# The second Hadamard read by token, then row: layout of z1, z2 and the quantised rows in an attention plus ternary-MLP kernel

## The chip, the cores and the metric

The kernel runs on the 8 cores of one Trainium2 chip. Each core takes one half (1024 tokens) of one of four sequences, and all cores run the same program. A core has TensorE (the 128x128 matmul array; PE in the profile, with PEld for the loads of its stationary operand), VectorE (DVE), ScalarE (ACT), GpSimd (POOL) and SyncE (SP, which only issues transfers here). The metric is the device time of the slowest core in microseconds (us).

## The reference, cut to what matters

```
xn = layernorm(x)
s  = attention(xn, ...)                       # 16 heads, one shared key and value, layernorm after Wout
gate, up = bitlinear(xn, w_gate), bitlinear(xn, w_up)     # I = 8192 columns
inter    = silu(gate) * up
z    = fwht(inter)                            # Walsh-Hadamard transform over the 8192 columns
zq   = clip(round(z * 128 / max|z|), -128, 127)           # per token; max over all 8192 columns
down = zq @ ternary(w_down).T                 # 8192 -> 2048, scaled back per token
out  = x + s * silu(down)
```

Weights are ternary (-1, 0, 1 times one scale). The transform of length 8192 is made as a product of two: a Hadamard matrix of 128 across partitions (the first, in the middle stage) and one of 64 over the 64 slabs of 128 columns (the second, in the last stage). The per-token maximum needs all 8192 values of a token before any can be quantised.

## The kernel before, in words

There are three stages. The first (to about 780 us) is the layernorm, attention and its output product. The second (to about 1664 us) makes gate, up, their product and the first Hadamard for 64 slabs, and stores the result z1 to DRAM as a high and a low bf16 part. The third, the only one that the change touches, goes through 8 windows of 128 tokens (`NW = 8`). In each window there are 8 groups (`NG = 8`) of 8 rows (`QG = 8`): a group is 8 slabs of 128 rows for 128 tokens, 1024 values on each partition. Group number m = 8 w + g.

The path of one group through the third stage:

- SyncE loads z1 of the group into `z1r[:, m % 3]` (L500), laid out [row q, high or low part h, token t]: 8 x 2 x 128 bf16 values. The ring has three places, and a load waits until the second Hadamard of group m - 3 is done.
- `second` (L765 to L774) makes the second Hadamard on TensorE: two halves `hb`, each into a PSUM bank `pzw[hb]` of 512 f32, each half the sum of two 128x512 matmuls (high part, low part) with the same stationary `sh64`. A half is 4 rows of 128 tokens. The moving operand is read in runs of 128 neighbouring bf16 values.
- ScalarE copies each half to `z2[:, g, :]` (`z_evict`, L1465).
- `zmax` (L1127 to L1139) takes the absolute maximum over the 8 rows for each token on VectorE (L1131 for the first group of a window, L1134 for the others, with L1135 to merge). z2 lies by row, then token, so the 8 values of one maximum are 512 bytes apart.
- When the window is complete, `max_to_tokens` and `scale_to_rows` bring the maximum across partitions on TensorE (`pq`), and `scales` works out the scale.
- `quant` multiplies z2 by the scale of each token, read from PSUM (L1155), and rounds (L1156). ScalarE writes the result as bf16 into `y2T[:, m % 9]` (`t_evict`, L1456).
- `down` (L784 to L803) makes 8 x 4 = 32 matmuls of 128x512 for a group: for each row k the stationary operand is the 128 tokens of `y2T[:, m % NY, k, :]`, the moving one a row of ternary weights in fp8 (`wd8k`, `wd8` or `wd8e`), into the four banks of `pd`. Every matmul has its own load of the stationary operand. The last window goes quarter by quarter (`down_by_quarter`).
- ScalarE takes silu (L1444), VectorE multiplies and adds (L1161, L1163), GpSimd stores.

The order on TensorE is written out in the loop at the end of the tensor program: the groups of window w + 1 go through `second` between the half groups of `down` of window w, in window 0 from its sixth half on, in window 1 from its third on, later from the start, one of them ahead of the first half. `silus` of window w must be done before `down` of window w + 1 overwrites `pd`.

Of the kernel before, what the change touches and what calls it, by code (L numbers as in the profile page):

```python
# [9 lines left out]
BF16 = mybir.dt.bfloat16  # L10
I32 = mybir.dt.int32
F8 = mybir.dt.float8e4
AF = mybir.ActivationFunctionType
# [16 lines left out]
NW, NG, QG = 8, 8, 8  # L30
NY = 9
# [21 lines left out]
def build_program():  # L53
# [28 lines left out]
    with es:  # L82
        def sbt(nm, shp, dt, st=es):
            return st.enter_context(nc.sbuf_tensor(nm, shp, dt))
# [4 lines left out]
        def pst(nm, shp, dt, st=es):  # L89
            return st.enter_context(nc.psum_tensor(nm, shp, dt))  # L90

        def sem(nm):
            return es.enter_context(nc.semaphore(nm))
# [7 lines left out]
        sh64 = sbt("sh64", [128, 128], BF16)  # L101
# [31 lines left out]
        ph = ExitStack()  # L133
# [87 lines left out]
        ph = ExitStack()  # L221
# [9 lines left out]
        sil = sbt("sil", [128, 3, 512], F32, ph)  # L231
        z1r = sbt("z1r", [128, 3, QG, 2, 128], BF16, ph)
        z2 = sbt("z2", [128, NG, 1024], F32, ph)
        y2T = sbt("y2T", [128, NY, QG, 128], BF16, ph)
        zmx = sbt("zmx", [128, 128], F32, ph)
        zmg = sbt("zmg", [128, 128], F32, ph)
        ph.close()
# [1 line left out]
        pd = pst("pd", [128, 2048], F32, pp)  # L239
        pzw = [pst(f"pzw{i}", [128, 512], F32, pp) for i in range(2)]  # L240
        pq = [pst(f"pq{i}", [128, 512], F32, pp) for i in range(2)]
# [30 lines left out]
        z2_mm, z2_ev, z_q, z_s2 = sem("z2_mm"), sem("z2_ev"), sem("z_q"), sem("z_s2")  # L272
# [287 lines left out]
        def tensor_prog(tensor):  # L560
            def mm(out, w, x, start, stop, skip=False):
                return tensor.matmul(out, w, x, start=start, stop=stop, skip_group_check=skip)  # L562
# [149 lines left out]
            for t8 in range(TT):  # L712
# [4 lines left out]
                for c in range(DC):  # L717
                    for n in (1, 2, 3, 0) if t8 == TT - 1 and c == 0 else range(4):
                        if c == 0 and t8 >= 2:
                            tensor.wait_ge(w_ev, 4 * (t8 - 2) + n + 1)  # L720
                        if t8 == TT - 1 and c == 0 and n == 0:
                            tensor.wait_ge(m_thr, 1)
                        t = mm(pwo[t8 % 2][:, n * 512:(n + 1) * 512], qhT[:, c, t8 * 128:(t8 + 1) * 128],
                               wout[:, c, n * 512:(n + 1) * 512], c == 0, c == DC - 1)
# [41 lines left out]
            def second(w, g):  # L766
                m = w * NG + g
                tensor.wait_ge(ld_z1[m % 3], 16 * (m // 3 + 1))
                for hb in range(2):
                    if m:  # L770
                        tensor.wait_ge(z2_ev, 2 * (m - 1) + hb + 1)
                    ps = pzw[hb][:, :].rearrange("p (q t) -> p q t", q=4)
                    mm(ps, sh64[:], z1r[:, m % 3, 4 * hb:4 * hb + 4, 0, :], True, False)
                    mm(ps, sh64[:], z1r[:, m % 3, 4 * hb:4 * hb + 4, 1, :], False, True).then_inc(z2_mm, 1)  # L774

            def max_to_tokens(w):
                tensor.wait_ge(zm_rdy, w + 1)
# [6 lines left out]
            def down(w, g, half):  # L784
                if half == 0:
                    tensor.wait_ge(t_ev, w * NG + g + 1)
                    if w == 0 and GLATE <= g < NG - 1:
                        tensor.wait_ge(wl_q, 8 * (g - GLATE) + 8)
                    elif w == 0 and g >= GRES:
                        tensor.wait_ge(ld_wd8[g], 16)  # L790
                ks = range(4 * half, 4 * half + 4)
                by_bank = (g, half) in ((0, 0), (NG - 1, 1))
                for k, n in [(k, n) for n in range(4) for k in ks] if by_bank else [(k, n) for k in ks for n in range(4)]:
                    q = g * QG + k
                    wrow = wd8k[:, q, :] if q < NRES else wd8[:, q - NRES, :] if q < AC - QG else wd8e[:, q - AC + QG, :]
                    if q == 0 and w:
                        tensor.wait_ge(d_silu, 4 * (w - 1) + n + 1)
                    t = mm(pd[:, n * 512:(n + 1) * 512], y2T[:, (w * NG + g) % NY, k, :], wrow[:, n * 512:(n + 1) * 512],
                           q == 0, q == AC - 1)
                    if q == AC - 1:  # L800
                        t.then_inc(d_mm, 1)
                if half == 1 and g < NG - 1:
                    t.then_inc(d_use, 1)  # L803

            def down_by_quarter(w):
                for n in range(4):
                    tensor.wait_ge(d_silu, 4 * (w - 1) + n + 1)
                    for q in range(AC):
                        g, k = q // QG, q % QG
                        if n == 0 and k == 0:  # L810
                            tensor.wait_ge(t_ev, w * NG + g + 1)
                        wrow = wd8k[:, q, :] if q < NRES else wd8[:, q - NRES, :] if q < AC - QG else wd8e[:, q - AC + QG, :]
                        t = mm(pd[:, n * 512:(n + 1) * 512], y2T[:, (w * NG + g) % NY, k, :],
                               wrow[:, n * 512:(n + 1) * 512], q == 0, q == AC - 1)
                    t.then_inc(d_mm, 1)

            for g in range(NG):
                second(0, g)
            max_to_tokens(0)
            scale_to_rows(0)  # L820
            for w in range(NW - 1):
                late = 6 if w == 0 else 3 if w == 1 else 0
                if w + 1 < NW and late == 0:
                    second(w + 1, 0)
                for s in range(2 * NG):
                    down(w, s // 2, s % 2)
                    if w + 1 < NW:
                        if 0 <= s + 1 - late < NG:
                            second(w + 1, s + 1 - late)
                        if s == 8 + late - late // 6:  # L830
                            max_to_tokens(w + 1)
                        if s == 9 + late - late // 6:
                            scale_to_rows(w + 1)
            down_by_quarter(NW - 1)

        def vector_prog(vector):
            vq = Seq(vsem)

            def after(n):
                vector.wait_ge(vsem, n)  # L840
# [147 lines left out]
            for h in range(H):  # L988
# [7 lines left out]
                for b in range(3):  # L996
                    nq = 3 if b < 2 else 2
                    ps = pav[b][:, 0:nq * 129].rearrange("p (q e) -> p q e", e=129)
# [37 lines left out]
            for t in range(TT):  # L1036
                p = t % 2
# [3 lines left out]
                for c in range(4):  # L1041
                    n = vq.at(vector.bn_stats(stats6[:, p, c, :], pwo[p][:, c * 512:(c + 1) * 512]))
# [83 lines left out]

            def zmax(w, g):  # L1127
                vector.wait_ge(z2_ev, 2 * (w * NG + g) + 2)
                rows = z2[:, g, :].rearrange("p (q t) -> p t q", q=QG)
                if g == 0:  # L1130
                    vq.at(vector.tensor_reduce(zmx[:], rows, AX.X, ALU.max, apply_absolute_value=True))  # L1131
                else:
                    after(vq.n)
                    after(vq.at(vector.tensor_reduce(zmg[:], rows, AX.X, ALU.max, apply_absolute_value=True)))  # L1134
                    t = vector.tensor_max(zmx[:], zmx[:], zmg[:])  # L1135
                    if g == NG - 1:
                        t.then_inc(zm_rdy, 1)
                    else:
                        vq.at(t)  # L1139
# [10 lines left out]
                vector.wait_ge(zs_mm, w + 1)  # L1150

            def quant(w, g):
                rows = z2[:, g, :].rearrange("p (q t) -> p q t", q=QG)
                scale = pq[w % 2][:, 128:256].rearrange("p (o t) -> p o t", o=1).broadcast_to([128, QG, 128])
                after(vq.at(vector.tensor_mul(rows, rows, scale)))  # L1155
                vector.tensor_scalar(z2[:, g, :], z2[:, g, :], 127.0, MAGIC, ALU.min, ALU.add).then_inc(z_q, 1)  # L1156

# [7 lines left out]
            def ternary_late(i):  # L1165
                vector.wait_ge(wl_sgn, i + 1)
                vector.scalar_tensor_tensor(wd8[:, 8 * GLATE - NRES + i, :], wdr[:, i % 3, :], thrB[:, 2:3], wsl[:],
                                            ALU.is_gt, ALU.min, saturate=False).then_inc(wl_q, 1)

            zmax(0, 0)  # L1170
            zmax(0, 1)
            zmax(0, 2)
            zmax(0, 3)
            zmax(0, 4)
# [3 lines left out]
            ternary_late(0)  # L1178
            scales(0)
            quant(0, 0)  # L1180
            quant(0, 1)
            ternary_late(1)
            quant(0, 2)
            ternary_late(2)
            quant(0, 3)
# [40 lines left out]
        def scalar_prog(scalar):  # L1226
# [117 lines left out]
            for n in range(H * TA):  # L1344
                scalar.wait_ge(s_mm, n + 1)
                if n >= 8:
                    m = n - 8
# [25 lines left out]
            for t in range(TT):  # L1373
                p = t % 2
# [72 lines left out]
            def t_evict(w, g):  # L1447
                m = w * NG + g
                scalar.wait_ge(z_q, m + 1)
                if m >= NY:  # L1450
                    used = m - NY
                    if used % NG == NG - 1:
                        scalar.wait_ge(d_mm, 4 * (used // NG + 1))
                    else:
                        scalar.wait_ge(d_use, (NG - 1) * (used // NG) + used % NG + 1)
                scalar.activation(y2T[:, m % NY, :, :], z2[:, g, :].rearrange("p (q t) -> p q t", q=QG), AF.Identity,  # L1456
                                  bias=nmag[:, 0:1]).then_inc(t_ev, 1)

            def z_evict(w, g):
# [21 lines left out]
            z_evict(0, 7)  # L1481
            sign_late(1)
            t_evict(0, 0)
            t_evict(0, 1)
            sign_late(2)
            t_evict(0, 2)
            sign_late(3)
            t_evict(0, 3)
# [93 lines left out]
```

## Time and profile before

| | |
|---|---|
| time, median of 3 runs | 2257.14 us (2255.81 to 2259.79) |
| the profiled execution: its own time | 2252.84 us |
| its span on the slowest core (core 5) | 2251.3 us |
| spans of the 8 cores | 2230.9 to 2251.3 us |
| PE busy | 2038.4 us, 91% |
| PE weight loads (beside matmuls) | 1003.8 us, 45% |
| DVE busy | 1479.4 us, 66% |
| ACT busy | 1364.6 us, 61% |

The profile shows one core, the slowest. Busy times are the union of an engine's instructions, so overlapping matmuls are not counted twice. The mean length of one matmul includes the way through the array; the pace of a stream is the difference of starts, or the busy time divided by the count. PEclk is the granted clock of TensorE as a share of full speed: 1.00 is 2.4 GHz, and a stretch below it was in part at 1.2 GHz.

### The profile page before, as it was taken

The page shows a single profiled execution, that of the slowest core. Times are in us where ns is not written, and L with a number is a line of the kernel's source. Part 1 is how long each engine was busy: PE and PEld are TensorE (multiplying, and loading weights), DVE is VectorE, ACT ScalarE, POOL GpSimd, SP SyncE. Part 2 cuts the span into 40 slices and gives each one's busy share as a digit, 9 for nine tenths or more (in the row PEclk, how much of TensorE's full clock was granted, in tenths as well). Part 3 has the DMA queues.
Part 4 walks back from the last instruction along what each step waited for, and adds up shares of the span by engine and source line. Part 5 has one row for each costly group of instructions (what it writes and reads, how often), then busy time and mean ns, then how long its engine had stood idle before and what let it go on. Part 6 is the DMA issues. An engine that isn't in the chain of part 4 may idle for free.

```text
span 2251.3 us, 32448 instructions; the slowest of 8 cores (2230.9 to 2251.3 us)
## 1 busy us (share of the span) xinstructions
PE 2038.4 (91%) x11204; PEld 1003.8 (45%) x11204; DVE 1479.4 (66%) x1426; ACT 1364.6 (61%) x1349; POOL 63.3 (3%) x119
## 2 busy tenths in 40 slices
PE   3488979999998999999999999999956898999997
PEld 2354446666443444444444444444422343444443
DVE  7875566667235666666669988888847566665651
ACT  5766589999675777677767666666624233333320
POOL 0000000000000000000000000000000011110111
PEclk8699989999999999999999999999987999999998
DMA  7997889997795999899968879899948444443322
GB/s 206 270 285 208 252 258 279 282 296 280 260 338 183 334 332 333 307 320 326 319 235 267 273 265 322 307 308 305 305 145 296 127 127 131 131 114 107 109 59 72
DMA packets 147840, 544.40 MB, mean 242 GB/s; under 512 B 11232, under 2 KB 76896, under 8 KB 95328
## 3 DMA queue, kind: packets, MB, share of 16 engines
q1 hardware_dynamic: 137264, 487.80, 65.1%
q0 software_dynamic: 10416, 54.53, 10.2%
q8 instruction: 93, 1.52, 0.3%
q14 instruction: 67, 0.55, 0.1%
HBM read 501.39 MB, written 58.72 MB: 249 GB/s over the span
## 4 chain that ended last, share of the span: by engine, by line
PE 63%; DMA 13%; DVE 9%; ACT 7%; issue 6%; SPq 1%; DVEq 0%; ACTq 0%; POOL 0%; POOLq 0%
PE pd L562 18%; PE pu L562 14%; PE pg L562 13%; DMA wdraw<-WdT 4%; PE psS L562 4%; DMA wraw<-WuT 4%; PE pav L562 4%; ACT attnU L1352 4%; PE qp L562 3%; PE pzw L562 2%; PE pz L562 2%; DMA z1r<-z_scr 2%; PE pwo L562 1%; DMA xt<-x_own 1%; DVE wd8s L1090 1%
## 5 line engine op out<-in xcount | busy, mean ns | idle before, releaser
L562 PE MATMUL pg<-iaT,wt 128*128 128x512 bf16 x2048 | 452.5, 379 | 1.7 <-DVE gs L1106 1.4
L562 PE MATMUL pu<-iaT,wt 128*128 128x512 bf16 x2048 | 453.6, 380 | 0.0
L1018 DVE SCALAR_TENSOR_TENSOR wt<-wraw,thrB,wsg 128x2048 fp8e4<-128x2048 f32 x128 | 295.9, 2348 | 35.7 <-ACT wsg L1363 35.3
L562 PEld LDWEIGHTS pg<-iaT,wt 128*128 128x128 fp8e4 x2048 | 200.3, 98 | 243.8 <-issue 2.8
L562 PEld LDWEIGHTS pu<-iaT,wt 128*128 128x128 fp8e4 x2048 | 200.8, 98 | 242.4 <-issue 1.9
L1352 ACT ACTIVATE attnU<-psS,ksc 128x1024 bf16<-128x1024 f32 x256 | 263.3, 1113 | 9.7 <-PE psS L562 7.7
L1363 ACT ACTIVATE wsg<-wraw,thrB 128x2048 bf16<-128x2048 f32 x128 | 250.0, 1994 | 14.5 <-DMA wraw<-WuT 11.2
L562 PE MATMUL pd<-wd,y2T 128*128 128x512 fp8e4 x1024 | 229.6, 382 | 0.0
L1398 ACT CAST yhi<-yv 128x1024 bf16<-128x1024 f32 x64 | 66.9, 1045 | 211.8 <-DVE yv L1119 211.8
L562 PE MATMUL pd<-wd8k,y2T 128*128 128x512 fp8e4 x768 | 178.3, 389 | 14.5 <-ACT sil L1444 11.0
L1465 ACT COPY z<-pzw 128x512 f32<-128x512 f32 x128 | 69.3, 588 | 188.6 <-PE pzw L562 188.4
L562 PE MATMUL psS<-qhT,khT 128*128 128x512 bf16 x512 | 154.3, 383 | 18.0 <-ACT attnU L1352 14.5
L938 DVE TENSOR_REDUCE wabs<-wraw 128x1 f32<-128x2048 f32 x72 | 162.0, 2279 | 11.4 <-DMA wraw<-WuT 7.1
L1134 DVE TENSOR_REDUCE zmg<-z 128x128 f32<-128x1024 f32 x56 | 106.0, 1892 | 79.9 <-ACT z L1465 78.5
L562 PEld LDWEIGHTS pav<-vT,attnU 128*128 128x128 bf16 x2048 | 134.1, 98 | 50.6 <-issue 2.5
L562 PEld LDWEIGHTS pd<-wd,y2T 128*128 128x128 bf16 x1024 | 100.8, 98 | 120.1 <-issue 3.5
L562 PE MATMUL pav<-vT,attnU 128*128 128x129 bf16 x2048 | 153.2, 220 | 0.5 <-ACT attnU L1352 0.4
L1456 ACT ACTIVATE y2T<-z,nmag 128x1024 bf16<-128x1024 f32 x64 | 73.5, 1149 | 127.9 <-DVE z L1156 123.2
L1078 DVE TENSOR_TENSOR z1st<-pz,z1st 128x1024 bf16<-128x1024 f32 x64 | 78.4, 1225 | 109.8 <-ACT z1st L1404 109.1
L562 PEld LDWEIGHTS pd<-wd8k,y2T 128*128 128x128 bf16 x768 | 76.4, 100 | 110.3 <-issue 24.1
L1425 ACT ACTIVATE wdsg<-wdraw,thrB 128x2048 bf16<-128x2048 f32 x50 | 99.1, 1993 | 38.8 <-DMA wdraw<-WdT 34.2
L562 PE MATMUL qp<-wq,xaT 128*128 128x512 bf16 x512 | 117.9, 384 | 0.5 <-DVE aivB L913 0.5
(151 smaller groups left out, 2291.0 us busy)
## 6 DMA issues: line engine op xcount, KB each, us to landing
wraw<-WgT SPq DMA_DIRECT2D x126, 1024.0 KB, 10.6
wraw<-WuT SPq DMA_DIRECT2D x126, 1024.0 KB, 11.7
wdraw<-WdT SPq DMA_DIRECT2D x101, 1024.0 KB, 11.8
z_scr<-z1st SPq DMA_DIRECT2D x64, 512.0 KB, 8.2
z1r<-z_scr SPq DMA_DIRECT2D x64, 512.0 KB, 5.4
xt<-x_own SPq DMA_DIRECT2D x8, 1024.0 KB, 10.9
wq<-WqG POOLq DMA_DIRECT2D x4, 2048.0 KB, 20.3
xt<-x_oth SPq DMA_DIRECT2D x8, 1024.0 KB, 7.9
```

What stands on the lines that cost most here:

```text
L562: return tensor.matmul(out, w, x, start=start, stop=stop, skip_group_check=skip)
L938: vector.tensor_reduce(slab_out(k), wraw[:, k % 4, :], AX.X, ALU.add, apply_absolute_value=True).then_inc(m_dve, 1)
L1018: vector.scalar_tensor_tensor((wt0, wt1)[oc % 2][:, mi, :, :], wraw[:, sl, :], thrB[:, mi:mi + 1], (wsg0, wsg1 if oc else wsg0)[mi][:], AL ...
L1078: vector.tensor_sub(z1st[:, oc % 2, :, 1, :], pzw3, z1st[:, oc % 2, :, 0, :]).then_inc(z_lo, 1)
L1090: vector.scalar_tensor_tensor(wd8s[:, s % 2, :] if s >= 0 else wd8k[:, ternary_slabs[j], :], wd_tile(k), thrB[:, 2:3], wdsg[:, j % 2, :], ...
L1134: after(vq.at(vector.tensor_reduce(zmg[:], rows, AX.X, ALU.max, apply_absolute_value=True)))
L1352: scalar.activation(attnU[:, n % 8, :], psS[n % 2][:, :], AF.Exp, scale=ksc[:, n % TA:n % TA + 1]).then_inc(s_exp, 1)
L1363: scalar.activation((wsg0, wsg1 if oc else wsg0)[mi][:], wraw[:, sl, :], AF.Sign, bias=thrB[:, mi:mi + 1]).then_inc(w_sgn, 1)
L1398: scalar.copy(yhi[:, oc % 2, :], yv[:]).then_inc(y_hi, 1)
L1425: scalar.activation(wdsg[:, j % 2, :], wd_tile(k), AF.Sign, bias=thrB[:, 2:3]).then_inc(wd_sgn, 1)
L1456: scalar.activation(y2T[:, m % NY, :, :], z2[:, g, :].rearrange("p (q t) -> p q t", q=QG), AF.Identity, bias=nmag[:, 0:1]).then_inc(t_ev, 1)
L1465: scalar.copy(z2[:, g, hb * 512:(hb + 1) * 512], pzw[hb][:, :]).then_inc(z2_ev, 1)
```

## The change

The three tiles get the token outside and the row inside.

- `second` splits a group by tokens and no more by rows: half `hb` is the 64 tokens from 64 hb on, all 8 rows. The output of a half is [64 tokens, 8 rows], dense in PSUM. The moving operand is read in that order from the unchanged `z1r`: neighbouring elements are one row apart, 256 bf16 values or 512 bytes, and after 8 of them the read goes on by one token (2 bytes). The number and size of the matmuls stay.
- z2 then lies as [token, row]. `zmax` reads the 8 values of a token side by side; `quant` reads z2 straight and the scale with each value repeated 8 times; both halves are still waited for.
- `y2T` is [token, row], written straight by ScalarE; `down` takes row k of it as stationary operand, which is now 128 values at a step of 8 elements (16 bytes).

Each engine's instructions stand in the same order as before, with the same waits and the same counts.

```diff
-        y2T = sbt("y2T", [128, NY, QG, 128], BF16, ph)
+        y2T = sbt("y2T", [128, NY, 128, QG], BF16, ph)
...
-                    ps = pzw[hb][:, :].rearrange("p (q t) -> p q t", q=4)
-                    mm(ps, sh64[:], z1r[:, m % 3, 4 * hb:4 * hb + 4, 0, :], True, False)
-                    mm(ps, sh64[:], z1r[:, m % 3, 4 * hb:4 * hb + 4, 1, :], False, True).then_inc(z2_mm, 1)
+                    ps = pzw[hb][:, :].rearrange("p (t q) -> p t q", q=QG)
+                    z1 = z1r[:, m % 3, :, :, 64 * hb:64 * hb + 64].rearrange("p q h t -> p h t q")
+                    mm(ps, sh64[:], z1[:, 0, :, :], True, False)
+                    mm(ps, sh64[:], z1[:, 1, :, :], False, True).then_inc(z2_mm, 1)
...
-                    t = mm(pd[:, n * 512:(n + 1) * 512], y2T[:, (w * NG + g) % NY, k, :], wrow[:, n * 512:(n + 1) * 512],
+                    t = mm(pd[:, n * 512:(n + 1) * 512], y2T[:, (w * NG + g) % NY, :, k], wrow[:, n * 512:(n + 1) * 512],
...
-                rows = z2[:, g, :].rearrange("p (q t) -> p t q", q=QG)
+                rows = z2[:, g, :].rearrange("p (t q) -> p t q", q=QG)
...
-                rows = z2[:, g, :].rearrange("p (q t) -> p q t", q=QG)
-                scale = pq[w % 2][:, 128:256].rearrange("p (o t) -> p o t", o=1).broadcast_to([128, QG, 128])
+                rows = z2[:, g, :].rearrange("p (t q) -> p t q", q=QG)
+                scale = pq[w % 2][:, 128:256].rearrange("p (t o) -> p t o", o=1).broadcast_to([128, 128, QG])
...
-                scalar.activation(y2T[:, m % NY, :, :], z2[:, g, :].rearrange("p (q t) -> p q t", q=QG), AF.Identity,
+                scalar.activation(y2T[:, m % NY, :, :], z2[:, g, :].rearrange("p (t q) -> p t q", q=QG), AF.Identity,
```

`down_by_quarter` changes its stationary operand in the same way.

## Rows read from the trace of the kernel before

**Rows 1.** Windows view: busy us per engine (x instructions), PEclk, DMA share, GB/s

```profile
1662.00:1664.20 2.20, 1.69 (x4) 0.41 (x4) 0.21 (x1) 0.00 (x0) 0.00 (x0) 0.65 0.00 0
1930.86:1993.46 62.60, 62.60 (x293) 28.76 (x292) 38.47 (x48) 20.51 (x29) 6.41 (x12) 1.00 0.43 118
```

**Rows 2.** Timeline of PE, part of window 3: start, us, instructions [idle before]

```profile
1930.86 1.03 PE L562 MATMUL pzw<-z1r,sh 128*128 128x512 bf16 x4
1931.73 3.62 PE L562 MATMUL pd<-wd8k,y2T 128*128 128x512 fp8e4 x16
1935.18 1.03 PE L562 MATMUL pzw<-z1r,sh 128*128 128x512 bf16 x4
```

**Rows 3.** Timeline of PE, where it waits in the third stage

```profile
1747.06 1.08 PE L562 MATMUL pzw<-z1r,sh 128*128 128x512 bf16 x4 [4.09 <-ACT z L1465]
...
1769.20 1.86 PE L562 MATMUL pzw<-z1r,sh 128*128 128x512 bf16 x4 [2.97 <-DMA z1r<-z_scr]
...
1795.70 12.21 PE L562 MATMUL pd<-wd8k,y2T 128*128 128x512 fp8e4 x48 [4.55 <-ACT sil L1444]
...
1859.99 1.03 PE L562 MATMUL pzw<-z1r,sh 128*128 128x512 bf16 x4
...
1867.44 5.30 PE L562 MATMUL pd<-wd8k,y2T 128*128 128x512 fp8e4 x16 [6.43 <-ACT sil L1444]
```

**Rows 4.** Groups by line, whole span, DVE: busy us, mean ns

```profile
L938 DVE TENSOR_REDUCE wabs<-wraw 128x1 f32<-128x2048 f32 x72 | 162.0, 2279 | 11.4 <-DMA wraw<-WuT 7.1 <-DMA wraw<-WgT 4.1
L1134 DVE TENSOR_REDUCE zmg<-z 128x128 f32<-128x1024 f32 x56 | 106.0, 1892 | 79.9 <-ACT z L1465 78.5 <-DVE zmx L1135 0.2
L1155 DVE TENSOR_TENSOR z<-z,pq 128x1024 f32<-128x1024 f32 x64 | 77.8, 1215 | 13.6 <-PE pq L562 13.6
L1005 DVE TENSOR_TENSOR oh<-pav,avr 128x384 bf16<-128x384 f32 x32 | 17.9, 558 | 5.3 <-DVE avr L1002 4.8
L1143 DVE TENSOR_REDUCE zm<-pq 128x1 f32<-128x128 f32 x8 | 2.3, 291 | 24.3 <-PE pq L562 24.3
```

**Rows 5.** Timeline, end of the opening of the third stage

```profile
1702.40 1.02 PE L562 MATMUL pzw<-z1r,sh 128*128 128x512 bf16 x4 [2.67 <-DMA z1r<-z_scr]
1703.08 1.07 ACT L1465 COPY z<-pzw 128x512 f32<-128x512 f32 x2 [1.65 <-PE pzw L562]
...
1704.33 1.87 DVE L1134 TENSOR_REDUCE zmg<-z 128x128 f32<-128x1024 f32 x1 [0.40 <-ACT z L1465]
1706.30 0.29 DVE L1135 TENSOR_TENSOR zmx<-zmx,zmg 128x128 f32<-128x128 f32 x1
1706.51 2.35 DVE L1167 SCALAR_TENSOR_TENSOR wd<-wdr,thrB,wsl 128x2048 fp8e4<-128x2048 f32 x1
1708.77 0.28 DVE L1143 TENSOR_REDUCE zm<-pq 128x1 f32<-128x128 f32 x1
```

**Rows 6.** Timeline of PE and PEld at the end of stage two, low clock

```profile
1662.68 0.62 PE L562 MATMUL pz<-ylo,sh 128*128 128x512 bf16 x1
1663.10 0.63 PE L562 MATMUL pz<-yhi,sh 128*128 128x512 bf16 x1
...
1663.10 0.15 PEld L562 LDWEIGHTS pz<-ylo,sh 128*128 128x128 bf16 x1 [0.28 <-issue]
```

**Rows 7.** Groups by line, third stage from 1700 us, weight loads of down

```profile
L562 PEld LDWEIGHTS pd<-wd,y2T 128*128 128x128 bf16 x1024 | 100.8, 98 | 120.1 <-issue 3.5
L562 PEld LDWEIGHTS pd<-wd8k,y2T 128*128 128x128 bf16 x768 | 76.4, 100 | 110.3 <-issue 24.1
L562 PEld LDWEIGHTS pd<-wd8e,y2T 128*128 128x128 bf16 x256 | 25.0, 98 | 29.8
```

**Rows 8.** Timeline of PE in attention: eight short matmuls, each with its load

```profile
522.43 0.62 PE L562 MATMUL pav<-vT,attnU 128*128 128x129 bf16 x8
522.88 0.59 PE L562 MATMUL psS<-qhT,khT 128*128 128x512 bf16 x2
```

More of the change, by code:

```diff
@@ L812, in down_by_quarter @@
                         wrow = wd8k[:, q, :] if q < NRES else wd8[:, q - NRES, :] if q < AC - QG else wd8e[:, q - AC + QG, :]
-                        t = mm(pd[:, n * 512:(n + 1) * 512], y2T[:, (w * NG + g) % NY, k, :],
+                        t = mm(pd[:, n * 512:(n + 1) * 512], y2T[:, (w * NG + g) % NY, :, k],
                                wrow[:, n * 512:(n + 1) * 512], q == 0, q == AC - 1)
```

## The prediction

> **What bounds the kernel now.** I read three views in turn. The windows view says what the third stage is limited by: in window 3 TensorE is busy for 62.60 of 62.60 us at the full clock, VectorE for 38.5 us and ScalarE for 20.5 us [rows 1]. The timeline of TensorE shows how these are filled: four matmuls of the second Hadamard (pzw) start at 1930.86 us, sixteen of down (pd) at 1931.73, the next four at 1935.18 [rows 2]. So four take 0.87 us and sixteen 3.45 us: 0.216 us each, whichever it is, with no gap. A window is 8 groups of 4 and 256 of down. Once down runs, the places where TensorE waits over 1 us are few: 4.09, 2.97, 4.55 and 6.43 us, in the first two windows and at the start of the third [rows 3]. VectorE's work is therefore free in nearly all of the stage, and every nanosecond added to a matmul there is paid in full. The change alters no instruction's place and no wait, only how five kinds of instruction address memory, so I cost each of these.
>
> **VectorE, the maximum.** The group view prices it. A reduction over 2048 neighbouring f32 values takes 2279 ns, one over 128 takes 291 ns [rows 4]: 1988 / 1920 = 1.035 ns a value and 158 ns fixed. The zmax reduction, whose values are 512 bytes apart, takes 1892 ns for 1024 [rows 4]: (1892 - 158) / 1024 = 1.69 ns a value. Read side by side it should take 158 + 1060 = 1218 ns, 0.67 us less. Over 64 reductions that is 43 us of VectorE, but it is worth something only where TensorE waits for a maximum. That is once: before the first window of down nothing else can run, and the chain there is last group of pzw, ScalarE's copy, the reduction at 1704.33, the merge, a ternary step, then the scale at 1708.77 [rows 5]. One reduction stands in it: 0.7 us. The 4.09 us wait is for ScalarE, the 2.97 for a transfer, the 4.55 and 6.43 for silu, which stands behind quant and the copies into y2T [rows 3]; quant starts when TensorE has delivered the scale, at a fixed place in its order. What is late in place of the reduction is nothing: 0.7 us is the gain.
>
> **VectorE's scale, ScalarE's copies.** Quant takes 1215 ns for 1024 values [rows 4], (1215 - 158) / 1024 = 1.03 ns each. It now repeats each scale 8 times; a multiply in attention that repeats one value 128 times takes 558 ns for 384, 1.04 ns each [rows 4]. Same pace: 0. If it did cost something (the 1.69 ns pace would add 0.67 us), the idle VectorE of a window, 24 us, covers 8 of them; only two or three stand before down in the first windows, 2 us at most. The copies from PSUM to z2 and from z2 to y2T read and write straight on both sides before and after: 0.
>
> **TensorE, the moving operand of the second Hadamard.** Before, it came in runs of 128 neighbouring values; now each value lies 512 bytes from the last. The trace has no matmul that reads so. Low bound: no cost, 0.216 us per matmul. High bound: the pace of VectorE's read with the same step, 1.69 ns a value [rows 4], times 512 = 867 ns. Between them lies the same row read as a ratio: the step made VectorE 1.69 / 1.035 = 1.64 times slower, which would be 353 ns here. A third figure is the pace of one column per tick of the lower clock: at the end of stage two, matmuls of the same shape start 0.42 us apart [rows 6] at a granted clock of 0.65 [rows 1], 0.83 ns a column, 427 ns in all. I take 427 ns: it is near the ratio of the nearest row and needs no more than that two values no longer come with one access. It adds 211 ns to each.
>
> How many are on the path? 64 groups of 4. Eight are the first window's, which mostly wait for loads and copies; of these only the last counts, and its four (1.02 us [rows 5]) grow by 0.8 us. Of the other 56, the group before the 4.09 us wait, two before the 2.97 us wait and the one at 1859.99 before the 6.43 us wait disappear in these waits [rows 3]. That leaves 52 groups x 4 x 0.211 = 43.9 us. The copies that follow have 42 us of ScalarE's idle in a window, and the loads of z1 wait for pzw only three groups back, so neither comes last.
>
> The Trainium skill (Advanced Engine Details and Errata, SBUF Cachelines) says that a line in SBUF is 16 bytes and that an engine needs at least two hits on one line to hide the access. By that rule both z1r at 512 bytes and y2T at 16 bytes lose, and one hit instead of two would be half the pace; the trace agrees for VectorE in sign (1.69 against 1.035 ns) and shows nothing for TensorE.
>
> **TensorE, the stationary operand of down.** 2048 loads now read at a step of 16 bytes. A load lasts 98 to 100 ns [rows 7] at full clock and 150 ns at the low one [rows 6]: the difference fits 128 columns at one per array cycle (53 and 107 ns) and some 44 ns fixed. In attention 8 matmuls of 129 columns with their loads take 522.43 to 522.88 us [rows 8], 56 ns each, so the fixed part is hidden too. Under a down matmul a load thus has 216 ns for 53 ns of reading: it may grow fourfold unseen. Low bound: 0. High bound: 1.69 ns a column is 217 ns, and with the 44 ns no longer hidden 261 ns, 45 ns too long, x 2048 = 92 us. At twice the old pace, as I take for the moving read, it is 107 + 44 = 151 ns: nothing. I take 0.
>
> The Trainium skill (TensorE: Matmul & The Clock Gate, Weight-path perf modes) allows fast weight loads a column step of up to 1,024 elements. By that rule the step of 8 costs nothing, by the cacheline rule above a load doubles; in both the sum stays as it is, but the first speaks for this zero and against the rival on loads below.
>
> **Sum.** 43.9 + 0.8 - 0.7 = 44.0 us. On the profiled execution's own 2252.8 us (span 2251.3 and 1.5 around it) that is 2296.8 us. That execution is 4.3 us below the median of the runs, 2257.1, so I put the median after at 2301 us.
>
> **The rivals.**
>
> - The step is free for TensorE: not slower. For it: the dense stream asks for only 2 bytes per 0.42 ns, and 98 ns loads beside it do not slow it [rows 2, 7], so there is some room on the reading side. Against it: VectorE's read with the very same step is 1.64 times slower. Then only the 0.7 us is left, 2256 us. It decides as long as a moving read takes under 216 ns, that is 0.42 ns a value. For a gain beyond 0.2% (4.5 us, about what a measurement of this kernel can tell from no change) there would have to be a second place where TensorE waits for the maximum, and the trace has none.
> - The access time is a property of the memory and not of the engine: 867 ns. For it: 1.69 ns is no whole multiple of VectorE's dense pace of 1.035 ns, which looks like a limit from outside the engine. Against it: TensorE's dense pace, 0.42 ns, is 2.5 times VectorE's, so its path should be wider. It gives 52 x 4 x 0.651 = 135 us, plus 2.6 us in the last group of the opening and 2 us for the three groups before, which outlast the load that covers them, less 0.7: +139, 2396 us.
> - The loads of down outgrow their cover: 261 ns against 216. It adds up to 92 us to the forecast: 2393 us (to the case before, 2488). For it: four times as long is exactly the 1.69 ns pace. Against it: it needs both that pace and the fixed part unhidden, which rows 8 contradict for dense loads. It shows first in the last window, where no pzw runs.
>
> **How the numbers follow.** Forecast (twice as long moving reads, loads hidden) 0.36, own range 2285 to 2320; free step 0.26; 867 ns with hidden loads 0.24; loads unhidden 0.14. The range of 2250 to 2420 holds the first three and a part of the last. Faster by over 0.2% only inside the free case: 0.04; within 0.2%: 0.22; slower: 0.74.
>
> **What would show it.** Right: pzw matmuls start 0.43 us apart and those of down still 0.216; window 3 grows from 62.6 by 32 x 0.211 = 6.8 to about 69.4 us; zmg near 1.22 us mean; loads of down up to 200 ns with TensorE still gapless; the last window's 256 matmuls unchanged (256 x 0.216 = 55.3 us); the waits of [rows 3] shorter. Wrong: pzw at 0.216 (free), pzw near 0.87 (memory's pace), down's starts further apart than 0.216 (loads), or a zmg that stays at 1.9 us, which would mean that its price is the 128 short sums and not the step.

## The result: 6.3% slower

The changed kernel takes 2405.1 us (median of 4 runs, 2401.27 to 2406.65) against 2258.07 us for the kernel before (median of 4 runs, 2255.81 to 2259.79). The ratio is 1.0634, with a 95% interval of 1.0597 to 1.067. The forecast was 2301 us in a range of 2250 to 2420: the direction and the place were right, the size was not. The loss is 147 us where the sum said 44. The nearest of the recorded times is that of the second rival, the one in which the access time belongs to the memory (2396 us). In several of the runs below some executions showed a lower granted clock on one die or on both and took longer; the times and ratios given are those of the other executions.

The windows view of the changed kernel has, after each stretch, its length, the busy time of PE, PEld, DVE, ACT and POOL (x instructions), PEclk, DMA share and GB/s. The first row is window 3, which answers to [rows 1]; the second window 6; the third one 16-matmul piece of down in window 4; the fourth the groups of pzw in the opening.

```profile
1994.55:2079.51 84.96, 84.96 (x294) 40.89 (x293) 33.02 (x48) 21.39 (x29) 6.41 (x12) 0.98 0.30 87
...
2249.43:2332.70 83.27, 83.27 (x293) 40.74 (x292) 33.04 (x48) 21.39 (x29) 6.42 (x12) 1.00 0.24 70
...
2089.84:2095.00 5.16, 5.16 (x18) 2.45 (x16) 1.51 (x2) 0.59 (x1) 1.06 (x2) 0.67 0.70 132
...
1683.50:1719.20 35.70, 27.87 (x32) 3.52 (x32) 10.29 (x13) 10.60 (x16) 1.57 (x3) 0.50 0.78 235
```

TensorE is still busy without a gap, but a window lasts 84.96 us, or 83.27, where it was 62.60. The timeline of TensorE says why; its rows answer to [rows 2]:

```profile
2249.43 3.61 PE L562 MATMUL pzw<-z1r,sh 128*128 128x512 bf16 x4
2252.86 3.63 PE L562 MATMUL pd<-wd8k,y2T 128*128 128x512 fp8e4 x16
2256.33 3.61 PE L562 MATMUL pzw<-z1r,sh 128*128 128x512 bf16 x4
```

From 2249.43 to 2252.86 us four matmuls of the second Hadamard take 3.43 us, 0.858 us each where it was 0.216. The sixteen of down take 3.47 us, 0.217 each, as before. Eight groups of four at 0.642 us more a matmul are 20.5 us, which with 62.60 makes 83.1; window 6 takes 83.27.

The groups by line of the changed kernel (busy us, mean ns, idle before it) give the other terms, to be held against [rows 4, 7]:

```profile
L562 PE MATMUL pzw<-z1r,sh 128*128 128x512 bf16 x256 | 229.9, 1036 | 19.0 <-DMA z1r<-z_scr 19.0
...
L1135 DVE TENSOR_REDUCE zmg<-z 128x128 f32<-128x1024 f32 x56 | 68.3, 1220 | 266.4 <-ACT z L1466 266.4
...
L562 PEld LDWEIGHTS pd<-wd8e,y2T 128*128 128x128 bf16 x256 | 36.7, 144 | 18.2
...
L1156 DVE TENSOR_TENSOR z<-z,pq 128x1024 f32<-128x1024 f32 x64 | 77.7, 1214 | 13.6 <-PE pq L562 13.6
```

The maximum became as cheap as it was meant to be, 1220 ns from 1892, and VectorE waits 266 us for its input instead of 79.9: the gain went into idle time, beside what the longer windows added to it. Loads last 144 ns from 98, unseen. Quant is unchanged.

The one place where the maximum was to be worth something is TensorE's wait for it at the end of the opening. Timeline of TensorE, the kernel before, then the changed one:

```profile
1706.74 0.77 PE L562 MATMUL pq<-sid,zmx 128*128 128x128 f32 x2 [3.32 <-DVE zmx L1135]
```

```profile
1701.78 17.38 PE L562 MATMUL pzw<-z1r,sh 128*128 128x512 bf16 x20 [7.76 <-DMA z1r<-z_scr]
1721.77 0.77 PE L562 MATMUL pq<-sid,zmx 128*128 128x128 f32 x2 [2.61 <-DVE zmx L1136]
```

The wait is shorter by 0.7 us, as the sum had it.

**Where the 147 us are.** The spans differ by 151.4 us (2402.7 and 2251.3). 8.1 us of it lie before the third stage, where no instruction differs: the last matmul of stage two starts at 1671.65 us instead of 1663.53, on another core of another execution. From there to the first pzw the two differ by 0.7 us the other way. The opening, from the first pzw to the first down, grew from 38.9 us (1676.07 to 1714.94) to 46.4 (1683.53 to 1729.96): +7.6. From there to the end it is 536.4 before and 672.7 after: +136.4. Of that, 56 groups x 4 x 0.642 make 143.8; the waits of 4.09 and 2.97 us [rows 3] are gone and the one of 6.43 is 3.85 (-9.6); three pieces of down of 16 matmuls run at a granted clock of 0.67 and take 5.16 us instead of 3.45 (+5.1), such as the one at 2089.84 above. That sums to 139.3. The remaining 3 us are about what the low clock cost in window 1 of the kernel before, where the first piece of down behind the 4.09 us wait took 5.14 us instead of 3.45, and the groups behind the 2.97 us wait lost 1.3 us; the changed kernel has no wait there. Behind the last matmul of stage two the two traces thus differ by 143.3 us, near the 147 of the medians.

### The profile page after: what moved, and what is told of

Read it like the earlier page. It is cut to its first block, busy times and chain, and to the rows that moved or that the text cites. A ratio compares the mean times of both kernels' runs of the same rounds, so it can differ in the third digit from the quotient of the medians.

```text
span 2402.7 us, 32448 instructions; the slowest of 8 cores (2381.1 to 2402.7 us)
## 1 busy us (share of the span) xinstructions
PE 2204.8 (92%) x11204; PEld 1099.0 (46%) x11204; DVE 1436.4 (60%) x1426; ACT 1371.3 (57%) x1349; POOL 62.8 (3%) x119
## 4 chain that ended last, share of the span: by engine, by line
PE 69%; DMA 11%; DVE 7%; ACT 6%; issue 5%; SPq 1%; DVEq 0%; ACTq 0%; POOL 0%; POOLq 0%
PE pd L562 18%; PE pu L562 14%; PE pg L562 12%; PE pzw L562 9%; PE psS L562 4%; DMA wraw<-WuT 4%; PE pav L562 4%; DMA wdraw<-WdT 3%; ACT attnU L1353 3%; PE qp L562 3%; PE pz L562 2%; DMA xt<-x_own 1%; PE pwo L562 1%; DVE wd8s L1091 1%; DVE stats L857 1%
## 5 line engine op out<-in xcount | busy, mean ns | idle before, releaser
L1466 ACT COPY z<-pzw 128x512 f32<-128x512 f32 x128 | 75.1, 588 | 328.3 <-PE pzw L562 328.3
L562 PE MATMUL pzw<-z1r,sh 128*128 128x512 bf16 x256 | 229.9, 1036 | 19.0 <-DMA z1r<-z_scr 19.0
L1135 DVE TENSOR_REDUCE zmg<-z 128x128 f32<-128x1024 f32 x56 | 68.3, 1220 | 266.4 <-ACT z L1466 266.4
L562 PEld LDWEIGHTS pd<-wd,y2T 128*128 128x128 bf16 x1024 | 146.8, 144 | 104.6 <-issue 35.8
L562 PEld LDWEIGHTS pd<-wd8k,y2T 128*128 128x128 bf16 x768 | 111.1, 145 | 120.6 <-issue 72.7
L1457 ACT ACTIVATE y2T<-z,nmag 128x1024 bf16<-128x1024 f32 x64 | 73.7, 1152 | 127.9 <-DVE z L1157 123.3
```

The lines of the kernel that those rows point to most:

```text
L1466: scalar.copy(z2[:, g, hb * 512:(hb + 1) * 512], pzw[hb][:, :]).then_inc(z2_ev, 1)
```

## Experiments

**The moving read alone.** The kernel before with this edit and nothing else:

```diff
-                    ps = pzw[hb][:, :].rearrange("p (q t) -> p q t", q=4)
-                    mm(ps, sh64[:], z1r[:, m % 3, 4 * hb:4 * hb + 4, 0, :], True, False)
...
+                    ps = pzw[hb][:, :].rearrange("p (t q) -> p t q", q=QG)
+                    z1 = z1r[:, m % 3, :, :, 64 * hb:64 * hb + 64].rearrange("p q h t -> p h t q")
+                    mm(ps, sh64[:], z1[:, 0, :, :], True, False)
```

> Only the moving read of the second Hadamard is taken from the changed kernel (512 bytes between neighbouring columns); z2, the maximum, quant and y2T stay by row, so z2 holds the values at other places than its readers assume. Theory (the moving read carries the whole loss): pzw matmuls start 0.86 us apart, zmg stays at 1.89 us, loads of down stay at 98 ns, and the time is 2405 us, within 5. Rival (the loads of down or the clock carry a part): the pace of pzw is the same but the time is at least 10 us under 2405.

Measured: 2405.43 us, ratio 1.0637 (1.0619 to 1.0654). Timeline of TensorE, and two groups by line:

```profile
2095.91 3.60 PE L562 MATMUL pzw<-z1r,sh 128*128 128x512 bf16 x4
2099.33 3.63 PE L562 MATMUL pd<-wd8k,y2T 128*128 128x512 fp8e4 x16
```

```profile
L1135 DVE TENSOR_REDUCE zmg<-z 128x128 f32<-128x1024 f32 x54 | 102.8, 1904 | 226.1 <-ACT z L1466 226.1
L562 PEld LDWEIGHTS pd<-wd,y2T 128*128 128x128 bf16 x1024 | 100.9, 99 | 147.1 <-issue 34.3
```

Four moving reads take 3.42 us, as in the changed kernel. The loads of down are at 98 to 103 ns and the maximum at 1904 ns, so nothing else of the change is in it, and it costs all that the change costs (1.0634). The theory holds. TensorE's wait for the last maximum of the opening is 3.26 us here, where the changed kernel has 2.61.

**The stepped load alone, first try.** y2T by token, with z2 left by row, so ScalarE has to write y2T at a step:

```diff
+        y2T = sbt("y2T", [128, NY, 128, QG], BF16, ph)
...
+                scalar.activation(y2T[:, m % NY, :, :].rearrange("p t q -> p q t"), z2[:, g, :].rearrange("p (q t) -> p q t", q=QG), AF.Identity,
```

> Only y2T lies by token: down reads its stationary at a step of 16 bytes, ScalarE writes y2T at that step, all else as before. Theory (a load may grow up to 216 ns unseen): loads last 144 ns instead of 98, down keeps 0.216 us a matmul, time within 0.2% of before (2253 to 2262 us). Rival (the stepped loads disturb the matmuls or their feeding): 2265 us or more, with down's starts further apart than 0.216 us.

Measured: 2428.75 us, ratio 1.0734 (1.0715 to 1.0753). Both expectations missed, because the run tested something else. Groups by line of ScalarE:

```profile
L1456 ACT ACTIVATE y2T<-z,nmag 128x1024 bf16<-128x1024 f32 x64 | 298.1, 5065 | 88.8 <-DVE z L1156 88.8
```

The copy into y2T takes 5.07 us instead of 1.15, 64 of them do not fit beside ScalarE's other work, silu comes late, and down waits for it, once for 28.46 us. The matmuls kept their pace. So the run says nothing on the load, and much on a stepped write.

**The stepped load alone, second try.** The tile and the load are those of the first try, and the write is made dense (against the kernel before):

```diff
-                scalar.activation(y2T[:, m % NY, :, :], z2[:, g, :].rearrange("p (q t) -> p q t", q=QG), AF.Identity,
+                scalar.activation(y2T[:, m % NY, :, :], z2[:, g, :].rearrange("p (t q) -> p t q", q=QG), AF.Identity,
```

> The stepped load alone again, this time without a stepped write: ScalarE copies z2 (by row) straight and densely into y2T, and down reads it at a step of 16 bytes, so it takes values at other places than they belong; all else as before. Theory (the 2429 us of the run in which ScalarE wrote y2T at a step of 16 bytes came from its copies of 5.07 us, the load itself is hidden): loads 144 ns, copies 1.15 us, 2257 us, within 0.2% of before. Rival (the stepped load costs by itself): over 2262 us.

Measured: ratio 1.0023 (0.9983 to 1.0063), medians 2264.22 and 2259.93 us. By time alone an effect of up to 0.6% isn't excluded. The trace does better:

```profile
L562 PEld LDWEIGHTS pd<-wd,y2T 128*128 128x128 bf16 x1024 | 146.8, 144 | 74.8 <-issue 2.2
...
L1456 ACT ACTIVATE y2T<-z,nmag 128x1024 bf16<-128x1024 f32 x64 | 73.6, 1151 | 127.8 <-DVE z L1156 123.9 <-PE pd L562 3.9
```

Loads last 144 ns, copies 1151 ns, matmuls of down start 0.216 us apart, and from the first down to the end of the span 533.9 us (1728.85 to 2262.7) against 536.4 before. No row shows a cost of the load.

**The load at wider steps.** In the kernel before, down takes its stationary operand from resident weights:

```diff
+            def column(w):
+                s = (1, 2, 4, 8, 16, 32, 64, 128)[w]
+                flat = wd8k[:, :, :].rearrange("p a d -> p (a d)").bitcast(BF16)
+                return flat[:, 0:128 * s].rearrange("p (t s) -> p t s", s=s)[:, :, 0]
...
+                    t = mm(pd[:, n * 512:(n + 1) * 512], column(w), wrow[:, n * 512:(n + 1) * 512],
```

> The kernel before, in which down takes its stationary operand from the resident ternary weights read as bf16 at a step that grows by window: 2, 4, 8, 16, 32, 64, 128 and 256 bytes (other values than the reference's). Theory (loads also pay by the line, at half the price of the moving read, since 16 bytes gave 144 ns): 98 ns at 2 and 4 bytes, 98 to 110 at 8, 144 at 16 bytes and the same at all wider steps; down at 0.216 us in all windows. Rival (the price grows with the step): over 200 ns at 64 bytes and more, with down's starts moving apart and the last windows longer than 62.6 us.

Measured, mean of a load: 98 to 102 ns at 2, 4 and 8 bytes, 113 at 16, 144 at 32, 64 and 128, 204 at 256 bytes. Groups by line of PEld, in window 3 (16 bytes) and window 7 (256 bytes):

```profile
L562 PEld LDWEIGHTS pd<-wd,wd8k 128*128 128x128 bf16 x128 | 14.5, 113 | 12.8
```

```profile
L562 PEld LDWEIGHTS pd<-wd,wd8k 128*128 128x128 bf16 x108 | 22.1, 204 | 1.2
```

Even at 204 ns the matmuls start 0.216 us apart (64 of them from 2190.62 to 2204.44 us, 13.82 us). The theory is right up to 128 bytes and the rival is right that 256 costs more, but not about the consequence. The last window alone doesn't lengthen a load: in the kernel before its loads take 98 ns like the others, and in the changed one 144 like the others. Why 16 bytes cost 113 ns here and 144 in y2T is open.

**The moving read at other steps.** One step for each window:

```diff
+            def stepped(flat, n, s):
+                inner = min(n, flat.shape[1] // s)
+                return flat[:, 0:inner * s].rearrange("p (i s) -> p s i", s=s)[:, 0:n // inner, :]
...
+                    z1 = stepped(z1r[:, m % 3, :, :, :].rearrange("p q h t -> p (q h t)"), 512, (256, 2, 4, 8, 16, 32, 64, 128)[w])
```

> The kernel before, in which the moving read of the second Hadamard has another step in each window (its values are then other ones): 512 bytes in window 0, then 4, 8, 16, 32, 64, 128 and 256 bytes, always 512 columns out of one 4 KB place. Theory (each new 16-byte line costs 1.67 ns, whatever the clock): starts 0.22 us apart at 4 bytes (4 values a line), 0.43 at 8 bytes (2 a line), 0.86 at 16 bytes and all wider ones. Rival (the price is for any read that isn't dense): 0.86 from 4 bytes on. Second rival (only far rows pay): 0.22 to 64 bytes, 0.86 at 256 and 512.

The timeline of TensorE has a group of four pzw and sixteen down in turn. The distance between two groups, less the 3.45 us of the sixteen, divided by four, is the pace of pzw. Pairs of groups at 4, 8, 16 and 64 bytes:

```profile
1758.82 1.06 PE L562 MATMUL pzw<-z1r,sh 128*128 128x512 bf16 x4
...
1763.18 1.07 PE L562 MATMUL pzw<-z1r,sh 128*128 128x512 bf16 x4
...
1814.89 1.97 PE L562 MATMUL pzw<-z1r,sh 128*128 128x512 bf16 x4
...
1820.15 1.97 PE L562 MATMUL pzw<-z1r,sh 128*128 128x512 bf16 x4
...
1887.27 3.76 PE L562 MATMUL pzw<-z1r,sh 128*128 128x512 bf16 x4
...
1894.32 3.76 PE L562 MATMUL pzw<-z1r,sh 128*128 128x512 bf16 x4
...
2054.80 3.59 PE L562 MATMUL pzw<-z1r,sh 128*128 128x512 bf16 x4
...
2061.68 3.59 PE L562 MATMUL pzw<-z1r,sh 128*128 128x512 bf16 x4
```

| bytes between columns | 2 | 4 | 8 | 16 | 32 | 64, 128, 256 | 512 |
|---|---|---|---|---|---|---|---|
| us a matmul | 0.216 | 0.23 | 0.45 | 0.90 | 0.92 | 0.86 | 0.86 |

(2 and 512 bytes are the kernels before and after.) The price follows the number of 16-byte lines. Both rivals fall: 4 bytes cost almost nothing, and 16 bytes as much as 512. In the opening of this run and of the changed kernel the same read goes at the same 0.86 us while the granted clock is 0.50, which is 1.2 GHz (the fourth row of the first view): sixteen matmuls take 13.9 us, twenty 17.4. At this step the pace doesn't depend on TensorE's clock.

**Runs of neighbours between jumps.**

```diff
+                    r = (1, 2, 4, 8, 16, 32, 64, 1)[w]
+                    z1 = z1r[:, m % 3, :, 0, 64 * hb:64 * hb + 64]
...
+                        z1 = z1.rearrange("p q (t r) -> p t q r", r=r)
```

> The kernel before, in which the moving read jumps 512 bytes after a run of neighbouring values, in window 0 after 1, then after 2, 4, 8, 16, 32 and 64 values; window 7 reads single values in turn from only two rows (values other than the reference's). Theory (1.67 ns a line): 0.43 us at runs of 2, 0.22 at 4 and more; window 7 at 0.86, since each value is on another line than the last. Rival (a line stays at hand for a while): window 7 at 0.22. Second rival (the jump itself costs): 0.86, 0.43, 0.32, 0.27 and on, never quite 0.22.

Timeline of TensorE, two groups at runs of 2 values:

```profile
1763.38 1.90 PE L562 MATMUL pzw<-z1r,sh 128*128 128x512 bf16 x4
...
1768.56 1.90 PE L562 MATMUL pzw<-z1r,sh 128*128 128x512 bf16 x4
```

Measured by the same reading: runs of 2 values 0.43 us a matmul, of 4 0.22, of 8 and more 0.216; window 7 (two rows in turn) 0.48. The jump itself costs nothing and the line does. Window 7 hit neither expectation: it is slower than dense and faster than a line a value.

**Several rows in turn.**

```diff
...
+                        z1 = flat.rearrange("p (q x) -> p x q", q=c)
+                        if w in (1, 3):
+                            z1 = z1[:, 0:512 // c, :].rearrange("p (o x) q -> p o x q", o=2)
+                        else:
+                            z1 = z1.rearrange("p (x o) q -> p o x q", o=8)[:, 0:2, :, :]
...
```

> The kernel before, in which the moving read takes single values in turn from several rows (other values). Window 1: two rows 2 KB apart, going on by 2 bytes; window 2: the same two rows, going on by 16 bytes, so that no line comes twice; windows 3 and 4: the same with four rows 1 KB apart; windows 5, 6, 7 (and 0): 2, 4 and 8 neighbouring lines 16 bytes apart, going on by 2 bytes. Two rows in turn took 0.48 us and eight 0.86. Theory (a line or two stay at hand): window 1 0.48, window 2 0.86, window 3 between, window 4 0.86, window 5 0.48. Rival (two rows lie in different banks and are read beside each other): window 2 as window 1, 0.48.

Timeline of TensorE, groups of window 1 (two rows, lines come again) and of window 2 (no line comes again):

```profile
1766.98 2.10 PE L562 MATMUL pzw<-z1r,sh 128*128 128x512 bf16 x4
...
1772.36 2.10 PE L562 MATMUL pzw<-z1r,sh 128*128 128x512 bf16 x4
...
1825.54 4.01 PE L562 MATMUL pzw<-z1r,sh 128*128 128x512 bf16 x4
...
1832.85 4.01 PE L562 MATMUL pzw<-z1r,sh 128*128 128x512 bf16 x4
```

Pace 0.48 us in window 1 and 0.97 in window 2; 0.86 and 0.91 with four rows; 0.49 with two neighbouring lines, 0.88 with four or eight. So a line does stay at hand when two are read in turn, at half the dense pace, and no more when it is four; the theory had four between the two, and window 2 at 0.86. The rival of two banks falls. The change cycles through eight rows, beyond what stays.

**The type.** The moving operand is fp8:

```diff
+                    z1 = stepped(wd8k[:, 0:2, :].rearrange("p q t -> p (q t)"), 512, (1, 2, 4, 8, 16, 32, 64, 128)[w])
```

> The kernel before, in which the second Hadamard takes its moving operand from the resident ternary weights in fp8, at a step of 1, 2, 4, 8, 16, 32, 64 and 128 bytes in windows 0 to 7 (other values). Theory (by line of 16 bytes, whatever the type): 0.22 us a matmul up to 4 bytes, 0.45 at 8, 0.86 to 0.92 at 16 and more. Rival (by elements stepped over): 0.45 at a step of 4 elements, 0.9 at 8.

Measured length of a group of four: 1.03 us up to 2 bytes, 1.06 at 4, 1.97 at 8, 3.76 at 16, 3.83 at 32, 3.59 at 64 and 128. Byte for byte these are the lengths of the bf16 run. The price goes by lines, not by elements stepped over, so the rival falls.

**VectorE's read.**

```diff
-                rows = z2[:, g, :].rearrange("p (q t) -> p t q", q=QG)
+                s = (1, 2, 4, 8, 16, 32, 64, 128)[w]
+                rows = z2[:, g, :].rearrange("p (a q s) -> p a s q", q=QG, s=s)
```

> The kernel before, in which the maximum reads its 8 values at a step that grows by window: 4, 8, 16, 32, 64, 128, 256 and 512 bytes (maxima of other values). Theory (VectorE pays by 16-byte line like the moving read, 1.69 ns each, and needs a value only every 1.035 ns): 1.22 us at 4 and 8 bytes (two values a line, 0.85 ns each), 1.89 us from 16 bytes on. Rival (only far values cost): 1.22 us up to 64 bytes.

Timeline of VectorE at 8 and at 16 bytes:

```profile
1784.35 1.22 DVE L1137 TENSOR_REDUCE zmg<-z 128x128 f32<-128x1024 f32 x1 [2.70 <-ACT z L1468]
...
1818.18 1.98 DVE L1137 TENSOR_REDUCE zmg<-z 128x128 f32<-128x1024 f32 x1 [2.41 <-ACT z L1468]
```

Measured: 1.22 us at 4 and 8 bytes, 1.98 at 16, 2.00 at 32, 1.87 to 1.91 at 64 to 512 bytes. The theory holds within about 0.1 us, and it shows that the reduction's old price was the line and not its many short sums.

**ScalarE's write.**

```diff
+                s = (1, 2, 4, 8, 16, 32, 64, 128)[w]
+                scalar.activation(y2T[:, m % NY, :, :].rearrange("p q t -> p (q t)").rearrange("p (i s) -> p s i", s=s),
...
```

> The kernel before, in which ScalarE writes the bf16 rows of y2T at a step that grows by window: 2, 4, 8, 16, 32, 64, 128 and 256 bytes (the values land at other places). Theory (a write of 2 bytes away from its neighbours costs, whatever the step): 1.15 us in window 0 and about 5 us from 4 bytes on. Rival (price by 16-byte line, as for the moving read): 1.15 at 4 bytes, about 2.5 at 8, 5 at 16 bytes and more. Second rival (it was a clash with down's stepped loads of the same tile, which are dense here): 1.15 to 2.2 us at every step.

Timeline of ScalarE at 8 and at 16 bytes:

```profile
1860.40 18.57 ACT L1457 ACTIVATE y2T<-z,nmag 128x1024 bf16<-128x1024 f32 x8 [12.29 <-DVE z L1156]
...
1924.74 36.72 ACT L1457 ACTIVATE y2T<-z,nmag 128x1024 bf16<-128x1024 f32 x8 [12.29 <-DVE z L1156]
```

Measured, busy time of a window's eight copies divided by eight: 1.15 us at 2 bytes, 1.44 at 4, 2.3 at 8, 4.6 at 16, 4.4 to 4.6 at 32 bytes and more. The theory (any step) and the second rival (a clash with loads) fall; the price goes by the line here too. The first try of the load pays this same price: its 5.07 us is a mean length of copies that overlap, and that mean is 5.03 us here at 16 bytes; divided like the figures above, its 298.1 us for 64 copies are 4.66.

**The turn made by the matmul's write.** The changed kernel, reading in runs and writing PSUM at a step:

```diff
-                    z1 = z1r[:, m % 3, :, :, 64 * hb:64 * hb + 64].rearrange("p q h t -> p h t q")
+                    ps = pzw[hb][:, :].rearrange("p (t q) -> p q t", q=QG)
+                    z1 = z1r[:, m % 3, :, :, 64 * hb:64 * hb + 64]
```

> The changed kernel with the turn moved from the read to the write of the second Hadamard: the moving operand is read in runs of 64 neighbouring tokens, and the matmul writes PSUM at a step of 8 f32 (32 bytes), so that z2 still lies by token and all the rest is as in the changed kernel. Theory (only reads from SBUF pay for a step): pzw at 0.216 us, 2257 us. Rival (a write to PSUM at a step pays too): at twice the length 2301 us, at four times 2405 us.

Timeline of TensorE:

```profile
1957.34 1.88 PE L562 MATMUL pzw<-z1r,sh 128*128 128x512 bf16 x4
1959.01 3.66 PE L562 MATMUL pd<-wd8k,y2T 128*128 128x512 fp8e4 x16
```

1.67 us for four, 0.42 each: twice the dense length. The time is 2306.5 us, ratio 1.0198 (1.0183 to 1.0213), within 6 us of the rival at twice the length. My theory that PSUM writes are free of it was wrong. The read isn't the cause: in runs of 64 values between jumps it took 0.216 us above.

**The turn made by ScalarE.** The second Hadamard is as before, and the copy out of PSUM turns:

```diff
+                    scalar.copy(z2[:, g, :].rearrange("p (t q) -> p q t", q=QG)[:, 4 * hb:4 * hb + 4, :],
+                                pzw[hb][:, :].rearrange("p (q t) -> p q t", q=4)).then_inc(z2_ev, 1)
```

> The turn is made by ScalarE's copy out of PSUM: the second Hadamard is as before, the copy writes z2 by token at a step of 32 bytes, the maximum reads 8 neighbouring values, and y2T lies by row as before, written from a stepped read of z2. Theory (ScalarE has 42 us idle in a window, the maximum stands once on the path): zmg 1.22 us, time 2257 us, at most 1 us better than before. Rival (stepped writes make the copies so long that TensorE waits for z2 or the opening grows): copies over 1 us each and 2262 us or more.

Measured: ratio 1.0038 (1.0015 to 1.0061), medians 2265.48 and 2259.93 us. Groups by line of ScalarE:

```profile
L1456 ACT ACTIVATE y2T<-z,nmag 128x1024 bf16<-128x1024 f32 x64 | 132.8, 2152 | 82.6 <-DVE z L1156 82.6
L1465 ACT COPY z<-pzw 128x512 f32<-128x512 f32 x120 | 120.2, 1108 | 126.2 <-PE pzw L562 126.2
```

The maximum takes 1219 ns, as wanted, and the copies take twice as long, which costs what the rival said: in the opening TensorE waits for ScalarE's copies between pzw groups, and at the third window it waits 8.24 us for silu instead of 6.43. It is the cheapest way to turn that was run, and still no gain: the maximum stands on the path once and the copies do so more often. None of the versions is faster than the kernel before.

## Why the prediction missed, step by step

- **What bounds the kernel**: right. TensorE fills the windows from the fourth on in both kernels, and what was added to its matmuls there was paid in full.
- **The maximum**: right, 1220 ns against 1218, and of the 43 us of VectorE only the 0.7 us at the end of the opening reached TensorE: it waits 2.61 us for the last maximum where it waited 3.32, and 3.26 in the run with the moving read alone.
- **Quant and the copies**: right, 1214 and 1152 ns.
- **The moving operand**: this step failed. "I take 427 ns" should have been 858; the high bound of the same step was 867. The row in hand was VectorE's read at the same step, 1.69 ns a value, and there were two ways to carry it over: as a ratio to the engine's dense pace (1.64) or as a time. I went near the ratio, on the grounds that no more was needed than two values no longer coming with one access, and that TensorE's path should be wider because it reads faster. The 427 ns itself, one column per tick of the lower clock, was a figure of another state of the engine; nothing tied it to a stepped read. The runs show a time: TensorE pays 0.858 / 512 = 1.68 ns a line, VectorE (1.892 - 0.158) / 1024 = 1.69, at either clock of TensorE and for either type. A ratio hides that, since VectorE needs a value only every 1.035 ns and TensorE every 0.42; the faster engine loses more. The sign against it was in the text: 1.69 is no whole multiple of VectorE's pace, which pointed to a limit outside VectorE.
- **The count of matmuls on the path**: four groups were taken as hidden in waits, 52 on the path. The waits of 4.09 and 2.97 us did vanish, and the one of 6.43 us shrank by 2.6: 56 groups less 9.6 us of waits are 134.2 us, and 52 groups at the measured pace 133.5. In the opening the step missed. Only the last group was to count, but the last five run back to back, twenty matmuls in 17.38 us from 1701.78 us on, and the opening grew by 7.6 us where the sum had 0.1 and the second rival 3.9 (2.6 and 2 for the groups, less 0.7 for the maximum).
- **The stationary operand**: right in result. That the size is near too (144 ns against 151) is luck: the 151 came from the same doubling that failed for the moving read. The rival that loads outgrow their cover is refuted: 1.69 ns a column doesn't hold for a load. At 16 to 128 bytes a step adds 15 to 46 ns in all, and even 204 ns stay hidden.
- **Not foreseen**: the low clock in three pieces of down, 5 us. The granted clock was 0.67 there although TensorE had no gap in the trace before it; the piece follows slow pzw groups. The run with the moving read alone has three such pieces after 1940 us too, the run at steps four; the kernel before has none behind its last wait, nor has the run with the write at a step (0.42 us a matmul). That the slow feeding brings it about is argued from that, not tested by itself.

The Trainium skill (Advanced Engine Details and Errata, SBUF Cachelines) describes 16-byte lines, and that is what the runs show for all three engines. The Trainium skill's "at least two hits on a cacheline" holds for VectorE (8 bytes 1.22 us, 16 bytes 1.98); TensorE at the full clock needs four hits (4 bytes 0.23 us, 8 bytes 0.45), so half the pace, as I read the rule, was the wrong sum. The Trainium skill's rule on PSUM (Advanced Engine Details and Errata, PSUM Cachelines), that a non-contiguous pattern slows matmuls, agrees with the stepped write to PSUM (0.42 against 0.216 us). The Trainium skill's rule on column steps of fast loads (TensorE: Matmul & The Clock Gate, Weight-path perf modes) is not contradicted: a load at a step gets longer by up to 46 ns at 128 bytes, and is still hidden.

## What to carry to other kernels

For reads by VectorE and for TensorE's moving operand, count the 16-byte lines that an access pattern touches and hold 1.7 ns a line against the engine's own pace: here the price found on the slow engine carried over as a time, not as a ratio, and hit the fastest engine hardest. It did not carry over to the stationary load (46 ns in all at 128 bytes) nor to ScalarE's bf16 write (about 4.4 ns a line), so each path needs its own row. When a tensor must be turned, first ask which engine has the time to pay: here VectorE was the cheapest place for a stepped read, and every move of it that was run (to TensorE's read, to its write, to ScalarE's copy) cost more than the 0.7 us it could give. Before relieving an engine, look at who waits for it; 43 us of VectorE's work saved only lengthened its idle time.

## What the runs showed of the hardware

- TensorE's moving read: 512 columns take 0.216 us dense, 0.23 at 4 bytes, 0.45 at 8, 0.90 and 0.92 at 16 and 32, 0.86 at 64 bytes and more; equal in bf16 and fp8, and at 512 bytes equal at a granted clock of 0.50 and 1.00. Two lines in turn take 0.48 to 0.49, four or more 0.86 to 0.91.
- TensorE's stationary read is far less sensitive: 98 ns up to 8 bytes, 113 or 144 at 16, 144 to 128 bytes, 204 at 256, all hidden under 216 ns matmuls.
- A matmul that writes PSUM at a step of 32 bytes takes twice as long, 0.42 us.
- ScalarE writing bf16: 1.15 us for 1024 values dense, 2.3 at 8 bytes, 4.4 to 4.6 from 16 bytes on. That is more than twice what 1024 f32 values cost it at 32 bytes, read (132.8 us for 64 copies, 2.08 us each, in the run in which ScalarE turns) or written (two copies of 512 in 2.00 us there). Why a bf16 write costs more is open.
- VectorE reading f32: free at 8 bytes, 1.87 to 2.00 us for 1024 values from 16 bytes on (1.22 dense). Steps of 16 and 32 bytes are a little dearer than wider ones on VectorE and TensorE alike; the cause is open.
